# Splitting the first two weight pieces of a fused attention and feed-forward kernel in halves, and making its identity matrix on GpSimd

## The edit

The identity is no longer loaded; GpSimd fills the tile with column minus row and compares it with zero. Pieces 204 and 205 are each loaded by two transfers of 128x512 values; ScalarE splits off the high part in two instructions, each after its own transfer, and VectorE the low part in two, each after its high half. TensorE waits for both halves.

```diff
+FIRST = [QKV + 2 * V, QKV + 2 * V + 1]
+HALVES = [slice(0, PIECE // 2), slice(PIECE // 2, PIECE)]
 ORDER = {
     "sp": (
-        "xload.0 identload.0 xload.1 load.204 xload.2 load.205 xload.3 load.0 load.202 load.1 load.2 load.200 "
...
+        "xload.0 xload.1 load.204 xload.2 load.205 xload.3 load.0 load.202 load.1 load.2 load.200 decload.0 "
...
-                if kind == "identload":
-                    sp.dma_start(ident[:, :], ident_d).then_inc(ident_in, 16)
...
-                    sp.dma_start(ring[:, i % RING, :], src).then_inc(piece_in[i % RING], 16)
+                    if n in FIRST:
+
+                        sp.dma_start(ring[:, i % RING, 0:PIECE // 2], src[:, 0:PIECE // 2]).then_inc(half_piece_in[FIRST.index(n)], 16)
+                        sp.dma_start(ring[:, i % RING, PIECE // 2:PIECE], src[:, PIECE // 2:PIECE]).then_inc(piece_in[i % RING], 16)
+                    else:
+                        sp.dma_start(ring[:, i % RING, :], src).then_inc(piece_in[i % RING], 16)
...
             nc.gpsimd.iota(pos[:, :], [[1, CH + 1]], base=0, channel_multiplier=0).then_inc(pos_ready, 1)
+            nc.gpsimd.iota(ident[:, :].bitcast(I32), [[1, P]], base=0, channel_multiplier=-1).then_inc(diagonal, 1)
+            pool.wait_ge(diagonal, 1)
+            nc.gpsimd.tensor_scalar(ident[:, :], ident[:, :].bitcast(I32), 0, None, ALU.is_equal).then_inc(ident_ready, 1)
...
-                if kind == "w_high":
+                if kind == "w_high" and n in FIRST:
+                    slot, count = slot_of(n)
+                    for part, (arrived, units) in zip(HALVES, ((half_piece_in[FIRST.index(n)], 16), (piece_in[slot], count))):
+                        act.wait_ge(arrived, units)
+                        nc.scalar.activation(split_of(n)[0][:, part], ring[:, slot, part], ACT.Copy).then_inc(wh_ready[n - QKV], 1)
+                elif kind == "w_high":
...
-                if kind == "w_low":
+                if kind == "w_low" and n in FIRST:
+                    slot, _ = slot_of(n)
+                    high, low = split_of(n)
+                    for i, part in enumerate(HALVES):
+                        dve.wait_ge(wh_ready[n - QKV], i + 1)
+                        ins = nc.vector.tensor_tensor(low[:, part], ring[:, slot, part], high[:, part].bitcast(F32), ALU.subtract)
+                    ins.then_inc(low_ready, 1)
+                elif kind == "w_low":
...
-                        pe.wait_ge(ident_in, 16)
+                        pe.wait_ge(ident_ready, 1)
...
-                        pe.wait_ge(wh_ready[piece - QKV], 1)
+                        pe.wait_ge(wh_ready[piece - QKV], len(HALVES))
```

More of the change, by code:

```diff
@@ L108, with build @@
 STATE_DONE = (2, 6, 10)
-def build(nc, x, w_qkv, w_proj, theta, w_gating, w_linear, ident_d, mask_d, qdec_d, kdec_d, half_d, out):
+def build(nc, x, w_qkv, w_proj, theta, w_gating, w_linear, mask_d, qdec_d, kdec_d, half_d, out):
     ctx = ExitStack()
@@ L193, in build @@
         x_in = [sem(f"x_in{t}") for t in range(C)]
-        th_in, ident_in, mask_in, dec_in, half_in = (
-            sem("th_in"), sem("ident_in"), sem("mask_in"), sem("dec_in"), sem("half_in"))
+        th_in, mask_in, dec_in, half_in = sem("th_in"), sem("mask_in"), sem("dec_in"), sem("half_in")
+        diagonal, ident_ready = sem("diagonal"), sem("ident_ready")
         piece_in = [sem(f"piece_in{r}") for r in range(RING)]
+        half_piece_in = [sem(f"half_piece_in{n}") for n in range(len(FIRST))]
         stored = sem("stored")
@@ L725, in constants @@
     mask = np.where(idx[None, :] >= idx[:, None], -1, 0).astype(np.int32)
-    return {"ident": np.eye(P, dtype=np.float32), "mask": mask, "qdec": qdec, "kdec": kdec, "half": half}
+    return {"mask": mask, "qdec": qdec, "kdec": kdec, "half": half}
 def laid_out(L0_attn_w_qkv, L0_attn_w_proj, L0_attn_theta, L0_ffn_w_gating, L0_ffn_w_linear):
```

## The program it belongs to

```python
def reference(L0_attn_x, L0_attn_w_qkv, L0_attn_w_proj, L0_attn_theta, L0_ffn_w_gating, L0_ffn_w_linear):
    x = L0_attn_x                                   # (8, 512, 512) float32
    xn = _layernorm(x, axis=-1)
    s = _L0_attn_ref(xn, L0_attn_w_qkv, L0_attn_w_proj, L0_attn_theta)
    g = _silu(_L0_ffn_ref(xn, L0_ffn_w_gating, L0_ffn_w_linear))
    return x + s * g

def _L0_attn_ref(x, w_qkv, w_proj, theta):
    qkv = x @ w_qkv.T
    q, k, v = jnp.split(qkv, 3, axis=-1)            # 16 heads of 32
    ...
    q = _lrpe(q, theta, offset=0)                   # [x*cos, x*sin]
    k = _lrpe(k, theta, offset=0)
    y = _lightning_attn(q, k, v, slopes)            # linear attention with decay, chunks of 128
    ...
    return y @ w_proj.T

def _L0_ffn_ref(x, w_gating, w_linear):             # operands cast to float8
    ff_gate = _qdot(x, w_gating[0])
    gate_value = jax.nn.gelu(ff_gate)
    ff1 = _qdot(x, w_gating[1])
    return _qdot(gate_value * ff1, w_linear)
```

## Where the time went without the edit

| what | before |
|---|---|
| time, median of 3 runs (lowest to highest) | 125.11 us (124.9 to 125.45) |
| the profiled execution's own time | 126.87 us |
| its span on the slowest core (core 7) | 125.1 us |
| spans of cores 0 to 7 | 123.0, 122.8, 124.0, 124.2, 123.3, 123.5, 121.9, 125.1 us |
| granted TensorE clock, all cores | 0.996 to 1.000 |
| busy in the whole span: PE, DVE, ACT, POOL | 118.8, 92.1, 62.7, 4.6 us |
| PE busy from 0 to 12 us / 12 to 16 us / 16 to 20 us / 20 to 80 us | 9.96 of 12 / 2.58 of 4 / 3.96 of 4 / 60.0 of 60 us |
| DMA from 0 to 6 us / 6 to 12 us / 12 to 16 us | 124 / 270 / 325 GB/s |

### Profiler output for the unedited kernel

One profiled execution on the slowest core, in us unless ns is written; L12 is line 12 of the kernel. 1 busy time (PEld: TensorE's weight loads), 2 busy tenths in 40 slices (PEclk: granted clock), 3 DMA queues, 4 the chain that ended last, 5 costly groups with the idle time before them and its releaser, 6 DMA issues.

```text
span 125.1 us, 3032 instructions; the slowest of 8 cores (121.9 to 125.1 us)
## 1 busy us (share of the span) xinstructions
PE 118.8 (95%) x1257; PEld 78.8 (63%) x1257; DVE 92.1 (74%) x193; ACT 62.7 (50%) x107; POOL 4.6 (4%) x10
## 2 busy tenths in 40 slices
PE   6996799999999999999999999999999999999991
PEld 2343599676885677685756857565677647447491
DVE  1471889999999699997899898799799422024943
ACT  4013466498401930654599675879756503033030
POOL 1110440000000000000000000000000000000000
PEclk9999999999999999999999999999999999999999
DMA  3999999778369997798985500000000000000332
GB/s 76 173 267 295 318 339 256 294 229 311 102 225 266 414 341 246 250 190 267 366 325 153 235 0 5 5 0 0 8 5 0 5 0 0 0 5 0 137 115 84
DMA packets 6781, 19.73 MB, mean 158 GB/s; under 512 B 1008, under 2 KB 1520, under 8 KB 6768
## 3 DMA queue, kind: packets, MB, share of 16 engines
q1 hardware_dynamic: 6480, 19.53, 49.6%
q10 hardware_dynamic: 288, 0.00, 0.1%
HBM read 18.49 MB, written 1.05 MB: 156 GB/s over the span
## 4 chain that ended last, share of the span: by engine, by line
PE 82%; DMA 8%; DVE 3%; issue 1%; SPq 1%; POOL 1%; ACT 0%; DVEq 0%
PE s_ps L600 13%; PE gate_ps L630 11%; PE up_ps L630 10%; DMA xin<-in_x 8%; PE s_ps L711 6%; PE gate_ps L697 6%; PE up_ps L697 6%; PE s_ps L643 5%; PE s_ps L617 4%; PE s_ps L685 3%; PE kv_ps L617 2%; PE s_ps L677 2%; PE y_ps L711 2%; PE kv_ps L600 2%; PE y_ps L600 2%; PE kv_ps L666 2%
## 5 line engine op out<-in xcount | busy, mean ns | idle before, releaser
L630 PE MATMUL gate_ps<-x,wg 128*128 128x512 fp8e4 x64 | 16.6, 381 | 0.1
L630 PE MATMUL up_ps<-x,wg 128*128 128x512 fp8e4 x64 | 16.4, 379 | 0.0
L392 ACT ACTIVATE up<-up_ps 128x512 bf16<-128x512 f32 x16 | 9.5, 596 | 11.3 <-PE up_ps L630 11.3
L392 ACT ACTIVATE gate<-gate_ps 128x512 bf16<-128x512 f32 x16 | 9.5, 594 | 8.7 <-PE gate_ps L630 8.5
L551 DVE SCALAR_TENSOR_TENSOR g<-tanh,ffn 128x512 bf16<-128x512 bf16 x4 | 2.8, 692 | 13.3 <-ACT tanh L414 13.3
L504 DVE TENSOR_TENSOR st<-s_ps,mask 128x512 int32<-128x512 int32 x16 | 10.5, 685 | 1.0 <-PE s_ps L643 1.0
L630 PEld LDWEIGHTS up_ps<-x,wg 128*128 128x128 f16 x64 | 6.3, 98 | 7.5
L480 DVE TENSOR_SCALAR wg<-ring 128x1024 f16<-128x1024 f32 x16 | 10.9, 686 | 0.0
L581 PE MATMUL gate_ps<-zero 128*128 128x512 bf16 x29 | 9.2, 479 | 1.2 <-DVE zero L420 1.2
L395 ACT ACTIVATE gate<-gate 128x512 bf16<-128x512 bf16 x16 | 10.1, 631 | 0.1
L401 ACT ACTIVATE act<-up 128x512 f16<-128x512 bf16 x16 | 9.7, 626 | 0.5 <-DVE up L545 0.5
(11 more groups left out here) (133 smaller groups left out, 221.3 us busy)
## 6 DMA issues: line engine op xcount, KB each, us to landing
ring<-in_w_gating SPq DMA_DIRECT2D x16, 512.0 KB, 6.3
ring<-in_w_linear SPq DMA_DIRECT2D x8, 512.0 KB, 7.6
ring<-in_w_qkv SPq DMA_DIRECT2D x6, 512.0 KB, 8.4
xin<-in_x SPq DMA_DIRECT2D x4, 256.0 KB, 6.4
ring<-in_w_proj SPq DMA_DIRECT2D x2, 512.0 KB, 9.0
out<-res SPq DMA_DIRECT2D x3, 256.0 KB, 2.0
qdec<-in_qdec SPq DMA_DIRECT2D x1, 256.0 KB, 6.1
kdec<-in_kdec SPq DMA_DIRECT2D x1, 256.0 KB, 8.3
```

The source lines that it names most:

```text
L392: nc.scalar.activation(buf[:, n % GU_RING, :], ps[:, :], ACT.Copy, scale=1.0 / F8).then_inc(ready, 1)
L630: ins = nc.tensor.matmul(ps[:, :], wg8[:, n, i, kb, :], x8[:, :, kb, :], start=kb == 0, stop=kb == KB - 1)
```

## Forecast, written ahead of the run

The prediction took the third x tile's landing on the slowest core to bound the kernel, by starting TensorE's stream. 125.1 us less 0.3 (landing) and 0.3 (low split) gave 124.5 us, between 123.2 and 125.7.

## On the chip

Run time went down by 0.82%.

The changed kernel took 124.70 us (median of 17 runs, 124.04 to 125.94); beside it on the same chips the kernel before took 125.93 us (median of 17 runs). The ratio is 0.9918 with a 95% interval of 0.9894 to 0.9943: 0.8% faster, about 1.0 us. The ratio, like the mean core spans further down, leaves out slow runs (a die of cores longer at a lower clock, or a time over 1.5% above the kernel's fastest), while the medians are of all runs and differ by 1.2 us. The profiled execution of the changed kernel took 125.4 us, with a span of 123.6 us on its slowest core.

What follows compares the result with a forecast made beforehand.

Steps and rivals of the forecast that it cites:

- The landing of the third tile sets the start of the stream.: Head of the slowest core: x's third tile lands at 12.07 us; statistics, rstd, norm, transpose follow, setting TensorE's start.
- The identity's transfer no longer stands ahead of the tile: 0.3 us.: Transfers before the third tile: the identity's 64 KB gone, about 0.25 us; 0.3 us put on the landing.
- The low split in two lets rstd finish sooner and frees the norm: 0.3 us, at best 0.4, and the later splits have slack.: Behind the landing: VectorE's halved split may let GpSimd's rstd finish in its shadow; 0.3 us counted, at best 0.4.
- the later splits have slack: VectorE's splits after the one beside the third tile's rstd: claimed to have slack; no gain counted.
- The forecast's path: Slowest core, from the third tile's landing: statistics, rstd, norm and transpose in line, up to TensorE's stream.
- Issues saved and added cancel; more and smaller packets may take some back.: Transfer queue: 0.42 us issue saved pays for piece 204's second issue; smaller packets of 204 and 205 may cost some.
- The forecast way to a slower kernel, 126.0 us: Doubled transfers ahead of the third tile slow its landing, say 1 us net; chance 0.18 for slower.
- The high split in halves is not the last wait.: ScalarE's high split of piece 204 (1.06 us from 11.43) ends sooner, but is not the last wait; no gain counted.
- The sum, 125.1 - 0.3 - 0.3 = 124.5 us: Whole kernel: 125.1 us before, less 0.3 for the landing and 0.3 for the low split, gives 124.5 us.

## Looking back

### Why the prediction was right, and where a term was mis-sized

The main cause of the measured 0.8%: two short delays were taken off the same way, the one that leads to TensorE's unbroken stream. The third tile of x lands sooner without the identity's transfer ahead of it, and VectorE's low split of w_v's pieces (the subtraction that gives their low part), cut in two, holds GpSimd's rstd step (the power for 1/sqrt) up for 0.53 us less. With these two edits alone the kernel took 0.9926 of the time before (0.9892 to 0.9961), against 0.9918 for the whole change, and the mean core span was 122.13 against 122.11 us. The identity alone gave 0.9975 (0.9947 to 1.0002), the low split alone 0.9986 (0.9958 to 1.0015), and the whole change with the low split left whole 0.9979 (0.9945 to 1.0013).

- "The landing of the third tile sets the start of the stream." Right for most cores: before, the transfer of x stood in the chain of six of eight cores, and on all eight the first feed-forward product came 11.67 to 11.69 us after the tile's statistics. It was too strong for the rest. The execution profiled before took 126.87 us and had one core with the statistics at 12.10 us; the others had them at 8.90 to 10.94. The slowest cores' two traces differ by 2.1 us at this point (12.10 and 10.02), the times of the two kernels by 1.0.
- "The identity's transfer no longer stands ahead of the tile: 0.3 us." Right in size, if low. With the identity made by GpSimd and nothing else changed, the median fell from 125.77 to 125.34 us and the mean core span by 0.29 us; in that profile no core waited more than 0.17 us for the tile. Added to the halved low split it took off 0.51 us (122.64 to 122.13), and added to all the halves 0.51 us (122.62 to 122.11). The landing itself moved by more than was forecast: on the mean of the eight cores the third tile landed at 9.9 to 10.2 us in the four kernels that transfer the identity and at 9.0 to 9.3 us in the four that do not, one profile each; much of that is not used, because VectorE is then busy with the second tile. The 0.47 us of its issue do not show: with the tile issued at 2.10 us (identity alone) the mean core span was 122.68 us, and 122.66 us with it issued at 2.57 (the whole change but for the low split).
- "The low split in two lets rstd finish sooner and frees the norm: 0.3 us, at best 0.4, and the later splits have slack." The mechanism is right, and this is the term that was mis-sized. With the low split halved alone, the way from the statistics to the first feed-forward product went from 11.68 to 11.08 us, 0.60 us. The third tile gave 0.46 us of it: its norm starts 2.21 us after its statistics in place of 2.67, and what VectorE does next, `x_lo` of the second tile, is sooner by the same. TensorE's products that the kernel has wait for this `x_lo` start 0.14 or 0.15 us after its end in either kernel, 3.50 us after the statistics in place of 3.96. The forecast's path went through the third tile's transpose instead; with the low split halved alone that started 2.92 to 2.94 us after the statistics on six cores and 3.15 or 3.16 on two, and the products at 3.50 to 3.52 on all eight. The other 0.14 us are the fourth tile's. Before, its transposes started 0.04 us after its norm had ended (18.50 + 0.55 = 19.05, 19.09), so they waited for it; changed, the norm ended 0.43 us ahead of them (15.50 + 0.54 = 16.04, 16.47). The step that failed is "the later splits have slack": the split of piece 205, which holds up the fourth tile's rstd, had none. Only the two pieces together were halved; what piece 205 gives alone was not run.
- "Issues saved and added cancel; more and smaller packets may take some back." Small, and open in its cause. With only the transfers halved the third tile was issued at 3.06 us in place of 2.58, and the mean core span grew by 0.21 us (ratio 1.0019, 0.9982 to 1.0055). But its statistics did not start later for it (9.93 us on the mean of the cores, 10.25 before), and where the transfers and the high split were halved on top of the low split, with the identity still transferred, the mean core span stayed (122.62 against 122.64 us). The forecast way to a slower kernel, 126.0 us, wanted 1 us from this; no run shows it.
- "The high split in halves is not the last wait." Right. Halved transfers and high split on top of the other two edits moved the mean core span by 0.02 us (122.13 to 122.11), within its error. The high split in halves was not run without the halved transfers.
- The sum, 125.1 - 0.3 - 0.3 = 124.5 us, against 124.70 us measured. The base was the median of three early runs, 125.11; by the ratio the kernel before stood at 125.7 us beside the changed one (124.70 / 0.9918). So the base was 0.6 us too low and the gain, 1.0 us, was 0.4 us larger than forecast: that the time came out within 0.2 us is in part luck.

The lines behind the account of the low split. The kernel before, core 7, and the changed kernel, core 3 (timelines: start, us, engine, line, operation). In each, the second tile's `x_lo`, the products that need it, the fourth tile's norm and its transposes:

```profile
15.23 0.69 DVE L467 TENSOR_TENSOR x_lo<-s_ps,x_hi 128x512 fp32r<-128x512 f32 x1
...
16.06 0.71 PE L617 MATMUL kv_ps<-wh,x_hi 128*128 128x256 f32 x4
...
18.50 0.55 DVE L461 TENSOR_SCALAR xn<-xin,mv,rstd 128x512 f32<-128x512 f32 x1 [0.44 <-POOL rstd L331]
...
19.09 0.66 PE L587 MATMUL s_ps<-ident,xn 128*128 128x128 f32 x4
```

```profile
12.69 0.68 DVE L481 TENSOR_TENSOR x_lo<-s_ps,x_hi 128x512 fp32r<-128x512 f32 x1
...
13.52 0.71 PE L638 MATMUL kv_ps<-wh,x_hi 128*128 128x256 f32 x4
...
15.50 0.54 DVE L475 TENSOR_SCALAR xn<-xin,mv,rstd 128x512 f32<-128x512 f32 x1
...
16.47 0.60 PE L608 MATMUL s_ps<-ident,xn 128*128 128x128 f32 x4
```

Whether the two parts need each other is not shown. Alone they took 0.29 and 0.33 us off the mean core span and together 0.81, which is 0.19 us more than their sum, with a standard error of 0.11. Counted from the kernel with only the transfers halved (123.18 us) they add up: 0.52 us for the identity (122.66), 0.57 for the low split (122.62) and 1.07 for both (122.11), each with the high split halved as well. Over all runs, then, the low split is worth 0.33 us in one comparison and 0.55 to 0.57 us in three. In the changed kernel the way is shorter by 0.6 us on three cores only and by 0.4 on five: on these TensorE comes to the products that need `x_lo` 3.64 to 3.71 us after the statistics, later than `x_lo` would let it, so its own list of work is the limit there.

One thing that takes a gain away again is seen. In the kernel with all halves and the identity transferred, two cores had their first feed-forward product at 21.36 and 21.41 us and ended at 122.7 and 124.6 us: on the second VectorE waited 2.7 us for a piece of w_linear near 51 us, and TensorE then 0.9 us for VectorE. The slowest core of the changed kernel needed 102.5 us from that product to the end, where four others needed 101.3; its VectorE waited 1.2 us for w_linear, but what TensorE waited for there, 0.7 us, the profile does not say.

How the low split held rstd back can be read to the hundredth. Before, the low split ran from 13.11 to 14.33 us and rstd, begun at 13.28, ended at 14.74, 0.41 us later; changed, the first half ran from 11.03 to 11.71 us and rstd, begun at 11.20, ended at 12.13, 0.42 us later. In both cases rstd ends 0.41 or 0.42 us after the one instruction of VectorE that it met, whole or half. The Trainium skill, page "SBUF — State Buffer", section "SBUF: two separate sides", says that VectorE and GpSimd share a port pair as "an exclusive lock, not a bandwidth split", held for the whole instruction by the one that starts first, and counts a VectorE instruction with two SBUF inputs among the holders against a GpSimd instruction that reads SBUF. The low split and rstd are such a pair, and the 0.41 and 0.42 us agree with it on GpSimd's side. The same section says that the other one blocks fully; here that is not seen on VectorE's side. The line of the low split in the changed kernel, core 3 (durations min/median/max in ns, then the first and last start):

```profile
L488 DVE TENSOR_TENSOR wl<-ring,wh x4: 680/682/685, 11.0 to 14.9; 128x512 fp32r<-128x512 f32 x4
```

The second halves, which run while GpSimd's step of 128x1 finishes, take as long as the first.

### What to carry to other kernels

When a tiny step of GpSimd on the critical path meets a long two-input instruction of VectorE, cut the long one in two: here that cost VectorE 0.06 us (1.28 against 1.22) and returned 0.53 us of each rstd step. A small constant that an idle engine can make in 0.8 us should not stand in the transfer queue ahead of data on the critical path. Before counting a later step as one with slack, look at what TensorE waits for there: here the fourth tile's norm ended 0.04 us before TensorE took it. And measure such a gain over all cores and with its parts together: here each part alone was within the noise of the slowest core, and the two together were not.

### What was not expected of the hardware

The same program, in one execution, had the statistics of its third tile start at 8.90 us on one core and 12.10 us on another, with the transfer issued at 2.58 or 2.59 us on both; in the kernel with only the identity moved to GpSimd the eight lay within 0.43 us (8.99 to 9.42), but there seven of them did not wait for the tile, and in the whole change they lay between 8.70 and 10.02 us. And the traffic that opens the kernel is not the only place where landings scatter: waits of VectorE for a piece of w_linear near 50 us went from none to 3.1 us between cores, and such a wait was on the slowest core in several of the profiled executions.
